# Turning 12 of 40 score units of each head by DMA transposes of float16 halves

## The edit

Twelve of the 40 units of a head, all 128x512 (the first unit of tiles 8 to 15 and the second unit of tiles 12 to 15), take another way. ScalarE writes the float16 high half of `prob` untransposed into one of three slots in SBUF, VectorE the low half beside it, and SyncE issues two DMA transposes, one for each half, from the slot into `pt`. These units take no work bank. A slot is written again when its two transposes have landed; the values of a chunk also wait for the transposes of that chunk; and an exponential waits until the low half of the unit five before it is written, if that was one of the twelve. The array of zeros becomes one column that is read by broadcast.

```diff
+SLOTS = 3
+DMA_UNITS = sorted([FIRST[i] for i in range(2 * TPC, NT)] + [FIRST[i] + 1 for i in range(3 * TPC, NT)])
+def by_dma(v):
+    return v % NU in DMA_UNITS
+def dma_before(v):
+    return sum(1 for n in range(v) if by_dma(n))
+def turned_before(v):
+    return v - dma_before(v)
+ND = len(DMA_UNITS)
+USES_OF_SLOT = ND // SLOTS
...
-        uses.append(("t", v))
+        if not by_dma(v):
+            uses.append(("t", v))
...
-        zeros = sb("zeros", [P, CH])
+        zeros = sb("zeros", [P, 1])
...
+        halves = [sb(f"half{part}", [P, SLOTS, CH], F16) for part in ("hi", "lo")]
...
 # TensorE, values
                 pe.wait_ge(lo_ready, after(h, NU, last + 1))
+                for n in range(max(0, dma_before(last + 1) - SLOTS), dma_before(last + 1)):
+                    pe.wait_ge(slot_landed[n % SLOTS], after(h, 32 * USES_OF_SLOT, 32 * (n // SLOTS + 2)))
 # TensorE, step
-                pe.wait_ge(exp_done, after(h, NU, v + 1))
-                bank_free(h, ("t", v), last)
-                for k in range(width(v) // P):
-                    ins = pe.transpose(...)
-                ins.then_inc(turned, 1)
+                if not by_dma(v):
+                    pe.wait_ge(exp_done, after(h, NU, v + 1))
+                    bank_free(h, ("t", v), last)
+                    for k in range(width(v) // P):
+                        ins = pe.transpose(...)
+                    ins.then_inc(turned, 1)
 # VectorE, low_parts
+                if by_dma(v):
+                    n = dma_before(v % NU) % SLOTS
+                    dve.scalar_tensor_tensor(out=halves[1][:, n, :], in0=prob[:, v % SBANKS, :], scalar=PSCALE,
+                                             in1=halves[0][:, n, :], op0=ALU.mult, op1=ALU.subtract).then_inc(lo_ready, 1)
+                    return
 # ScalarE, exponentials
+                if by_dma((v - SBANKS) % NU) and v >= SBANKS:
+                    act.wait_ge(lo_ready, after(h, NU, v - SBANKS + 1))
 # ScalarE, high_parts
+                if by_dma(v):
+                    n = dma_before(v)
+                    act.wait_ge(exp_done, after(h, NU, v + 1))
+                    act.wait_ge(slot_landed[n % SLOTS], after(h, 32 * USES_OF_SLOT, 32 * (n // SLOTS + 1)))
+                    act.activation(halves[0][:, n % SLOTS, :], prob[:, v % SBANKS, :], ACT.Copy,
+                                   scale=PSCALE).then_inc(hi_ready, 1)
+                    return
 # SyncE
             with sp.Fori(0, NH) as h:
+                for n, v in enumerate(DMA_UNITS):
+                    sp.wait_ge(lo_ready, after(h, NU, v + 1))
+                    sp.sem_inc(sp_steps, 1)
+                    for part in range(2):
+                        sp.dma_start_transpose(transposed(v, part), halves[part][:, n % SLOTS, :]).then_inc(
+                            slot_landed[n % SLOTS], 16)
                 sp.wait_ge(rl_ready, after(h, 1, 1))
```

More of the change, by code:

```diff
@@ L101 @@
 MULTI = multi_before(NU - 1)
+SLOTS = 3
[8 more added lines that the diff above has]
+USES_OF_SLOT = ND // SLOTS
+assert ND % SLOTS == 0
 def bank_order():
@@ L118 @@
 BEFORE = {use: USES[n - WBANKS] for n, use in enumerate(USES) if n >= WBANKS}
-assert (NU + 2 * NC) % WBANKS == 0
-assert all(USES[-k] == ("t", START + NU - k) for k in range(1, WBANKS + 1))
+assert (NU - ND + 2 * NC) % WBANKS == 0
 def adaln_block(nc, x, w_cq, q_scale, w_qn, w_qr, w_ckv, kv_scale, w_kn, w_v, w_kr, w_o,
@@ L684, in attend @@
         ys = sb("ys", [P, CH])
-        zeros = sb("zeros", [P, CH])
+        zeros = sb("zeros", [P, 1])
         rb, on = cosr[0:KVR, :], sinr[0:KVR, :]
-        oraw = sb("oraw", [KVR, S])
-        tmp = sb("tmp", [KVR, CH])
+        both = sb("oraw", [P, S])
+        oraw, tmp = both[0:KVR, :], both[KVR:P, 0:CH]
         prob = sb("prob", [P, SBANKS, CH])
+        halves = [sb(f"half{part}", [P, SLOTS, CH], F16) for part in ("hi", "lo")]
         pt = [[sb(f"pt{b}{part}", [P, n, CH], F16) for part in ("hi", "lo")] for b, n in ((0, 12), (1, 16))]
@@ L710, in attend @@
         lo_ready = sem("ptlo_ready")
+        sp_steps = sem("sp_steps")
+        slot_landed = [sem(f"slot_landed{n}") for n in range(SLOTS)]
         tmp_ready = sem("tmp_ready")
@@ L747, in parts @@
             eng.wait_ge(chain, base + 4)
-            eng.tensor_tensor(q_hi[:, cols], y[:, :], zeros[:, :], ALU.add).then_inc(chain, 1)
+            eng.tensor_tensor(q_hi[:, cols], y[:, :], zeros[:, 0:1].to_broadcast([P, CH]), ALU.add).then_inc(chain, 1)
             eng.wait_ge(chain, base + 5)
@@ L814, in step @@
                     return
-                pe.wait_ge(exp_done, after(h, NU, v + 1))
-                bank_free(h, ("t", v), last)
-                for k in range(width(v) // P):
-                    ins = pe.transpose(wbank[BANK[("t", v)]][:, k * P:(k + 1) * P],
-                                       prob[:, v % SBANKS, k * P:(k + 1) * P], ident[:, :])
-                ins.then_inc(turned, 1)
+                if not by_dma(v):
+                    pe.wait_ge(exp_done, after(h, NU, v + 1))
+                    bank_free(h, ("t", v), last)
+                    for k in range(width(v) // P):
+                        ins = pe.transpose(wbank[BANK[("t", v)]][:, k * P:(k + 1) * P],
+                                           prob[:, v % SBANKS, k * P:(k + 1) * P], ident[:, :])
+                    ins.then_inc(turned, 1)
                 for n in ahead(LEAD_S, v, last):
@@ L933, in high_parts @@
             def high_parts(h, v):
-                act.wait_ge(turned, after(h, NU, v + 1))
                 if starts_chunk(v):
                     act.wait_ge(pv_done, after(h, NC, chunk_of(v) + 1))
+                if by_dma(v):
[5 more added lines that the diff above has]
+                    return
+                act.wait_ge(turned, after(h, NU - ND, turned_before(v) + 1))
                 act.activation(transposed(v, 0), turned_bank(v), ACT.Copy, scale=PSCALE).then_inc(hi_ready, 1)
@@ L1011, in _ @@
                 sp.dma_start(sdn[:, f:f + 1], g["s_down"][f * P:(f + 1) * P].rearrange("(p a) -> p a", a=1)).then_inc(s_ffn, 16)
+            for n in range(SLOTS):
+                for part in range(2):
+                    sp.dma_start(halves[part][:, n, 0:2 * 32].bitcast(F32), ident_in[:, 0:32]).then_inc(slot_landed[n], 16)
             with sp.Fori(0, NH) as h:
                 row = sp.snap(h * KVR)
+                for n, v in enumerate(DMA_UNITS):
+                    sp.wait_ge(lo_ready, after(h, NU, v + 1))
+                    sp.sem_inc(sp_steps, 1)
+                    for part in range(2):
+                        sp.dma_start_transpose(transposed(v, part), halves[part][:, n % SLOTS, :]).then_inc(
+                            slot_landed[n % SLOTS], 16)
                 sp.wait_ge(rl_ready, after(h, 1, 1))
```

## What the kernel has to compute

```python
scores = jnp.einsum('bhqd,bhkd->bhqk', query, key) * scale
scores = jnp.where(causal[None, None, :, :], scores, -1000000000.0)
attn = jax.nn.softmax(scores, axis=-1)
out = jnp.einsum('bhqk,bhkd->bhqd', attn, value)     # S = 2048, 16 heads
out = out.transpose(0, 2, 1, 3).reshape(B, S, NH * VD)
return out @ W_o
```

## The kernel as it stood

| | before |
|---|---|
| time, median of 3 runs | 1277.42 us (1274.42 to 1278.31) |
| span of the profiled execution | 1275.7 us |
| mean granted TensorE clock | 0.974 of full speed |
| TensorE busy | 1191.6 us, 93% |
| VectorE busy | 939.4 us, 74% |
| ScalarE busy | 858.5 us, 67% |
| GpSimd busy | 588.6 us, 46% |
| DMA | 42.39 MB, mean 33 GB/s |

### One profiled run, no edit

How to read it: one execution, slowest core, us unless ns; L and a number is a source line. 1 busy time by engine, 2 the same in 40 slices (tenths; PEclk the granted TensorE clock), 3 DMA queues, 4 the chain that set the end, 5 groups by cost and what they waited for, 6 DMA issues and landing times. The chain is left out here.

```text
span 1275.7 us, 23145 instructions
## 1 busy us (share of the span) xinstructions
PE 1191.6 (93%) x6900; PEld 883.2 (69%) x6900; DVE 939.4 (74%) x1981; ACT 858.5 (67%) x2208; POOL 588.6 (46%) x511
## 2 busy tenths in 40 slices
PE   5859999999999999999999999999999998699997
PEld 5737676767676767676767676767677765487886
DVE  3888777868686868686868687777777777476554
ACT  2638786868686868686868687777777777254221
POOL 2537474646565656565647465655656440100000
PEclk8869999999999999999999999999999999799999
DMA  9220010100000000001010101010101010640001
GB/s 259 68 69 1 2 33 5 28 17 16 17 16 17 16 17 16 17 16 26 7 33 0 33 0 33 0 33 0 33 0 33 0 34 1 199 164 2 17 17 34
DMA packets 23163, 42.39 MB, mean 33 GB/s; under 512 B 5920, under 2 KB 15776, under 8 KB 20704
## 3 DMA queue, kind: packets, MB, share of 16 engines
q1 hardware_dynamic: 22496, 39.16, 11.5%
q0 software_dynamic: 640, 2.88, 0.8%
HBM read 31.42 MB, written 10.62 MB: 33 GB/s over the span
## 5 line engine op out<-in xcount | busy, mean ns | idle before, releaser
L924 ACT ACTIVATE prob<-scores,nm 128x512 f32<-128x512 f32 (+3 forms) x640 | 397.2, 630 | 37.5 <-DVE nm L857 27.4
L854 DVE TENSOR_REDUCE mx<-scores 128x1 f32<-128x512 f32 (+2 forms) x576 | 345.7, 613 | 52.8 <-PE scores L796 51.6
L818 PE MATMUL work<-ident,prob 128*128 128x128 f32 x2176 | 331.6, 275 | 19.1 <-DVE oraw L868 12.1
L818 PEld LDWEIGHTS work<-ident,prob 128*128 128x128 f32 x2176 | 250.7, 141 | 90.2 <-issue 32.0
L792 PE MATMUL scores<-k_hi,q_hi 128*128 128x512 f32 (+3 forms) x640 | 274.7, 429 | 6.1 <-DVE q_lo L752 6.1
L938 ACT ACTIVATE pt1hi<-work 128x512 f16<-128x512 f32 (+3 forms) x384 | 208.2, 548 | 100.2 <-PE work L818 98.7
L796 PE MATMUL scores<-k_hi,q_lo 128*128 128x512 f32 (+3 forms) x640 | 254.3, 397 | 0.0
L862 DVE SCALAR_TENSOR_TENSOR pt1lo<-work,pt1hi 128x512 f16<-128x512 f32 (+3 forms) x384 | 231.1, 616 | 15.2 <-ACT pt1hi L938 15.2
L793 PE MATMUL scores<-k_lo,q_hi 128*128 128x512 f32 (+3 forms) x640 | 234.4, 366 | 0.0
L740 POOL TENSOR_TENSOR yc<-y,cosr 64x512 f32<-64x512 f32 x60 | 76.9, 1282 | 337.6 <-ACT y L947 337.6
L862 DVE SCALAR_TENSOR_TENSOR pt0lo<-work,pt0hi 128x512 f16<-128x512 f32 (+3 forms) x256 | 143.3, 580 | 81.5 <-ACT pt0hi L938 81.4
(11 more groups left out here) (211 smaller groups left out, 1675.6 us busy)
## 6 DMA issues: line engine op xcount, KB each, us to landing
cosr<-rl_scratch SPq DMA_DIRECT2D x16, 512.0 KB, 4.6
ot_scratch<-sinr SPq DMA_DIRECT2D x16, 512.0 KB, 4.2
ot<-ot_scratch SPq DMA_DIRECT2D x16, 512.0 KB, 8.8
xs<-in_L_attn_x_dram SPq DMA_DIRECT2D x4, 512.0 KB, 15.8
xn<-in_L_attn_W_o_dram SPq DMA_DIRECT2D x1, 2048.0 KB, 9.6
x<-in_L_attn_x_dram SPq DMA_DIRECT2D x1, 2048.0 KB, 12.4
out_dram<-res SPq DMA_DIRECT2D x4, 512.0 KB, 2.9
z<-in_L_attn_W_dq_nope_dram POOLq DMA_DIRECT2D x1, 1024.0 KB, 8.0
```

Of the source, the lines that this page charges most:

```text
L818: ins = pe.transpose(wbank[BANK[("t", v)]][:, k * P:(k + 1) * P], prob[:, v % SBANKS, k * P:(k + 1) * P], ident[:, :])
L854: dve.tensor_reduce(mx[:, i, k:k + 1], b, AX_X, ALU.max).then_inc(unit_max, 1)
L924: act.activation(prob[:, v % SBANKS, 0:n], sbank[v % SBANKS][:, 0:n], ACT.Exp, bias=nm[:, i:i + 1], accum_out=lsum[:, i, k:k + 1]).then_in ...
```

## Measured

The edit cost 8.4% of the run time.

| | before | changed |
|---|---|---|
| time, median | 1277.11 us (4 runs) | 1384.11 us (1381.91 to 1385.9, 4 runs) |
| ratio to before | 1 | 1.084 (1.0822 to 1.0858) |
| span of the profiled execution | 1275.7 us | 1383.4 us |
| mean granted TensorE clock | 0.974 | 0.950 |

The change costs 107 us, 6.7 us for each of 16 heads. In the traces one head takes 62.0 us before (the four stores of `rl_scratch` start at 590.81 and 652.81 us) and 68.6 us after (643.17 and 711.75 us). The change also moves `tmp` into the unused upper half of `oraw`, which the diff above leaves out; the VectorE operation that reads it kept its median of 682 ns.

A forecast was written before the change was run, and what follows sets the result against it. The prediction took TensorE to bound the kernel where the change acts; of 76 us taken from it, 42 us would show, 1277 - 42 = 1235 us. It predicted 1236 us, range 1205 to 1335 us.

The forecast's parts named there:

- the one on the DMA side: DMA transposes must keep up with the units: 16 have some 1.6 us each, perhaps 2 us with slack; claimed to fit.
- TensorE's relief: On TensorE, 768 transposes (48 per head) go away at 0.099 us each, giving up 76 us.
- a bit over half, 42 us: Share of TensorE's 76 us expected as gain, where VectorE and ScalarE had idled waiting for transposes.
- ScalarE and VectorE keep one operation each for a unit, of about 0.6 us: For the moved units, both engines' operations stay about 0.6 us, now with a source in SBUF.
- The rate of the DMA transposes: In the last eight of twelve units, 16 transposes have some 1.6 us each before ScalarE is held, perhaps 2 us.
- the rival that was named: SBUF-to-SBUF transposes at 3.2 us each, 77 us per head, end near 1405 us or later; slower by over 0.3%: chance 0.38.
- The length of a head: A head of 40 units taken as 69 us, so the last 14 units span about 25 us.

## Afterwards

### Why the prediction was wrong

The forecast was 1236 us, faster, within 1205 to 1335 us; measured were 1384 us. The main cause is the end of each head: the product of the last chunk waits 3.26 us for the last DMA transposes, and then runs 6 to 14 of its matmuls at the lower clock. With the last two of the twelve units moved to an earlier place in the head the kernel took 1302.43 us in place of 1384.11, 82 us of the 107.

The step that failed is therefore the one on the DMA side: the forecast asked whether the transposes keep up with the units, and put the wait of the product for the last of them, and the clock behind that wait, at nothing. Two smaller terms were wrong as well. The sum of the forecast, 1277 - 42 = 1235 us, missed by 149 us: 82 us for the end of the head, 31 us for slowed low halves, and 37 us of relief that did not come, by the unrounded times.

- TensorE's relief, 768 transposes at 0.099 us, 76 us: the count holds, 1408 of 2176 transposes are left. Its worth was put too high, at "a bit over half, 42 us"; with three quarters of those transposes left out of the old kernel and no DMA in their place, 57 us of work, the kernel took 1266.54 against 1276.61 us, 10 us less. The forecast had named the reason, VectorE and ScalarE at over 90% between the products, but had not sized it: there the three engines take about as long as each other. With both causes of the slowdown taken away (the last two units moved, and most of GpSimd's rotation of the next queries left out) the changed kernel stood at 1271.85 us, 5 us under the one before, and in one stretch of it TensorE was busy 12.88, VectorE 13.95 and ScalarE 14.10 of 15 us. What holds it there among ScalarE, the score banks and the fixed leads stays open.
- "ScalarE and VectorE keep one operation each for a unit, of about 0.6 us": wrong for VectorE. The low half now reads both its inputs from SBUF, where before one came from PSUM. Beside GpSimd's work it took 1.2 us on average and up to 1.8 us, without it 0.64 to 0.69 us; the mean of all was 1023 ns. With GpSimd's rotation of the next queries cut from 512 to 32 columns it took 682 ns, and the kernel 1337.02 us, 47 us less; on top of the moved units the same cut was worth 31 us. The Trainium skill (SBUF — State Buffer, Who interferes with whom) says that an instruction of VectorE with two SBUF inputs contends with one of GpSimd that reads SBUF, and that DMA does not contend with a compute engine. The runs agree with both: 1023 against 682 ns, with the transposes unchanged.
- The rate of the DMA transposes, "some 1.6 us each before slots run out", perhaps 2 us: the rate is 1.2 to 1.3 us each, a pair in 2.7 us, so the rival that was named, transposes of 3.2 us each and an end at 1405 us or later, did not come about. No run shows 3.2 us, and that the time lies within 21 us of that rival's is chance. ScalarE waited for slots only 15.7 us in all. What failed is that this was read as a rate and not as a delay. The last unit of the twelve is number 37 and the product stands before the step of number 42. Of the four between, numbers 40 and 41 are the next head's first units of 128 and 256 keys, and TensorE was through them 3.3 us too early. From the last low half to the landing passed 5.9 us: 2.2 us behind the pair before, 1.2 us for the first issue, and 2.5 us from the second issue to its landing.
- The clock was not in the sum at all. Behind the wait the product's matmuls start 0.43 us apart in place of 0.22. With 13 matmuls, whose results nothing needs, added per head to fill the wait, the product ran 0.22 us apart throughout and the kernel took 1353.78 us, 30 us less with more work.
- The length of a head was taken as 69 us; before the change it is 62.0 us. This made the time for the transposes look larger than it is, but no step that failed hangs on it.

The account by the runs: the end of the head 82 us, of which the lower clock is 30 and the wait the other 52 (16 x 3.26 = 52), and 31 us for the slowed low halves, 112 us in all by the unrounded times; less the 5 us by which the kernel without both is under the one before, that is the 107 measured. Taken in the other order the shares are 65 and 47 us, so the end of the head is the larger either way. The kernel before was not run with GpSimd's rotation cut, but in its trace TensorE, VectorE and ScalarE together waited for GpSimd only 5.4 us.

### What to carry to other kernels

Work taken from the busiest engine was worth little here, because the next two were nearly as busy in the same stretch; leaving the work out of the old kernel measures that before anything is built. A transfer put in place of an engine's work must be judged by its delay at the last unit before whoever waits for it, with the queue's issue time of the pair before it, and a wait on TensorE costs more than its length where the clock falls behind it (here 1.9 us more for each 3.3 us). And an operation whose input moves from PSUM to SBUF should be looked at again beside GpSimd's work.

### What the runs showed of the hardware

- A DMA transpose of 128x512 float16 from SBUF to SBUF mostly held the issuing queue 1.19 to 1.27 us and landed 2.4 to 2.5 us after its issue began, by the medians; single ones of the changed kernel took up to 4.2 us.
- After an idle time of 3.24 to 3.28 us, nearly the same in 15 heads, TensorE ran between 6 and 14 matmuls at the lower clock; the number differed from head to head, and in three heads the first three matmuls behind the wait still ran at the higher clock.
- A low half of 128x512 with both inputs in SBUF took 0.68 us with GpSimd nearly idle and up to 1.8 us beside GpSimd's elementwise work, and GpSimd's operation grew from 1.27 to 1.6 us. With one input in PSUM the same operation took at most 0.69 us in the whole trace of the old kernel, where GpSimd was busy 46% of the time.
